# A graph network on one core: order of the setup's loads, fills and counts, and PSUM in place of SBUF for one layer's spread node rows

## The edit

In the setup, ScalarE's fills of `expand` wait until the three key loads have landed, and the last 48 of the 80 wait until the last tile row is computed (`s_ti`). SyncE's fills of `rec` move behind the node-first and tile stores. The piece counts go between the block masks of the first rounds (one count after each mask but the first) with an output buffer of their own, and the mask loop is written out. In the maximum layer the spread scans write to `ps_m` and the add reads them there; the carry to the next group is taken from there too. As `ps_m` also holds the messages, the next spread waits for their copy (`s_mv`) and follows the add in VectorE's order; ScalarE's next copy of node rows waits for the spread and no longer for the add.

```diff
--- before.py
+++ after.py
@@ -376,6 +376,7 @@
             below_in = sb_in(ctx, "below_in", [P, NB])
             sub_row = sb_in(ctx, "sub_row", [P, NB], I32)
             piece = sb_in(ctx, "piece", [P, PIECES, SUB], I32)
+            hits = sb_in(ctx, "hits", [P, 2, SUB], BF16)
             nfirst = sb_in(ctx, "nfirst", [P, NB])
             nnext = sb_in(ctx, "nnext", [P, NB])
             nnext_i = sb_in(ctx, "nnext_i", [P, NB], I32)
@@ -404,30 +405,35 @@
                     sp.dma_start(prevk, keyp[0:E].rearrange("(p c) -> p c", p=P)).then_inc(s_nb, 16)
                     sp.wait_ge(s_dv, 2)
                     sp.dma_start(startp.rearrange("(p c) -> p c", p=P), posf).then_inc(s_rows, 16)
+                    sp.wait_ge(s_nf, 1)
+                    sp.dma_start(firsts[0:NB * P, :].rearrange("(b p) c -> p (b c)", p=P), nfirst_i[:], allow_slow_non_contiguous=True).then_inc(s_nst, 16)
+                    sp.wait_ge(s_nst, 16)
+                    sp.dma_start(nnext_i[:], firsts[1:NB * P + 1, :].rearrange("(b p) c -> p (b c)", p=P), allow_slow_non_contiguous=True).then_inc(s_nn, 16)
+                    for c in range(NTS):
+                        a, b = 512 * c, min(NT, 512 * c + 512)
+                        sp.wait_ge(s_ti, c + 1)
+                        for o in range(2):
+                            sp.dma_start(tiles[o:o + 1, a:b], ti[0:1, c % 2, o, 0:b - a]).then_inc(s_tst[c % 2], 16)
                     sp.wait_ge(s_rm, 1)
                     places = rec.rearrange("(p r) c -> p r c", p=P)
                     for r in range(0, NG * T, RUN):
                         m = min(RUN, NG * T - r)
                         sp.dma_start(places[:, r:r + m, :], rinit[:, 0:m, :]).then_inc(s_rec, 16)
-                    sp.wait_ge(s_nf, 1)
-                    sp.dma_start(firsts[0:NB * P, :].rearrange("(b p) c -> p (b c)", p=P), nfirst_i[:], allow_slow_non_contiguous=True).then_inc(s_nst, 16)
-                    sp.wait_ge(s_nst, 16)
-                    sp.dma_start(nnext_i[:], firsts[1:NB * P + 1, :].rearrange("(b p) c -> p (b c)", p=P), allow_slow_non_contiguous=True).then_inc(s_nn, 16)
+                    sp.wait_ge(s_nn, 16)
+                    for q in range(2):
+                        at_least(sp, s_tst[q], 32 * ((NTS + 1 - q) // 2))
                     sp.wait_ge(s_rec, 16 * n_rec)
 
                 @block.scalar
                 def _(act):
                     filled = expand[0:E, :].rearrange("(p r) d -> p (r d)", p=P)
                     act.wait_ge(s_un, 1)
+                    act.wait_ge(s_k, 32)
+                    act.wait_ge(s_nb, 16)
                     for r in range(n_exp):
+                        if r == n_exp * 2 // 5:
+                            act.wait_ge(s_ti, NTS)
                         act.dma_start(filled[:, r * FILL:(r + 1) * FILL], unset).then_inc(s_exp, 16)
-                    for c in range(NTS):
-                        a, b = 512 * c, min(NT, 512 * c + 512)
-                        act.wait_ge(s_ti, c + 1)
-                        for o in range(2):
-                            act.dma_start(tiles[o:o + 1, a:b], ti[0:1, c % 2, o, 0:b - a]).then_inc(s_tst[c % 2], 16)
-                    for q in range(2):
-                        at_least(act, s_tst[q], 32 * ((NTS + 1 - q) // 2))
                     act.wait_ge(s_exp, 16 * n_exp)
 
                 @block.gpsimd
@@ -517,21 +523,26 @@
                     dve.tensor_copy(kk[:, :, 1], keys[0]).then_inc(s_kk, 1)
                     dve.wait_ge(s_kk, 2)
 
+                    def count_piece(b):
+                        dve.wait_ge(s_pc[b % PIECES], 16 * (b // PIECES + 1))
+                        at_least(dve, s_pu, b - 1)
+                        dve.tensor_scalar(hits[:, b % 2], piece[:, b % PIECES, :], node_id[:, b:b + 1], None, ALU.is_lt, ALU.add,
+                                          accum_out=below_in[:, b:b + 1]).then_inc(s_pu, 1)
+
                     for i in range(NR):
-                        def block_mask(j, u):
-                            at_least(dve, s_sum, j + (BR * i - 1))
-                            dve.tensor_scalar(mask[:, u], hi, iota_n[:, bass.ds(j + BR * i, 1)], None, ALU.is_equal).then_inc(s_m1, 1)
-                        by_two(dve, per[i], block_mask)
+                        for j in range(per[i]):
+                            b = BR * i + j
+                            at_least(dve, s_sum, b - 1)
+                            dve.tensor_scalar(mask[:, j % 2], hi, iota_n[:, b:b + 1], None, ALU.is_equal).then_inc(s_m1, 1)
+                            if b:
+                                count_piece(b - 1)
                         dve.wait_ge(s_sum, BR * i + per[i])
                         dve.tensor_tensor_scan(below[i][0:K3], ps_all[0:K3, 0:EPP], mask[0:K3, 0], 0.0, ALU.add, ALU.bypass).then_inc(s_tot, 1)
                         dve.wait_ge(s_tot, i + 1)
 
                     do = chain_on(s_sm)
-                    for b in range(NB):
-                        dve.wait_ge(s_pc[b % PIECES], 16 * (b // PIECES + 1))
-                        at_least(dve, s_pu, b - 1)
-                        dve.tensor_scalar(mask[:, b % 2, 0:SUB], piece[:, b % PIECES, :], node_id[:, b:b + 1], None, ALU.is_lt, ALU.add,
-                                          accum_out=below_in[:, b:b + 1]).then_inc(s_pu, 1)
+                    for b in range(NBLK - 1, NB):
+                        count_piece(b)
                     dve.wait_ge(s_pu, NB)
                     do(dve.scalar_tensor_tensor(nfirst[:], below_sub[:], float(SUB), below_in[:], ALU.mult, ALU.add))
                     dve.tensor_copy(nfirst_i[:], nfirst[:]).then_inc(s_nf, 1)
@@ -1274,6 +1285,7 @@
                 ps_t = ps_in(ctx, "m_ps_t", [P, 2, 512])
                 ps_m = ps_in(ctx, "m_ps_m", [P, 2048])
                 ps_f = ps_in(ctx, "m_ps_f", [P, 1024])
+                spread_rows = ps_m[:, 0:D * CW].rearrange("p (d c) -> p d c", c=CW)
                 flags_in = ps_f[:, 0:HD * CW].rearrange("p (d c) -> p d c", c=CW)
                 (s_w, s_wz, s_set, s_first, s_xv, s_F, s_Fm, s_R, s_car, s_z, s_zr, s_t, s_zT, s_msg, s_mv, s_S, s_cs, s_So) = (sem_in(ctx, "m_" + n) for n in (
                     "weights", "weights_zero", "edges_set", "first_rows", "node_rows_turned", "flags_spread", "flags_for_maxima", "node_rows_spread", "node_rows_carried",
@@ -1345,16 +1357,17 @@
                             dve.wait_ge(s_xv, g + 1)
                             dve.wait_ge(s_F, g + 1)
                             at_least(dve, s_car, g)
-                            dve.tensor_tensor_scan(Xv[q][:, 0:HD * CW], ps_f[:, 0:HD * CW], Xv[q][:, 0:HD * CW], 0.0, ALU.add, ALU.max)
-                            dve.tensor_tensor_scan(Xv[q][:, HD * CW:D * CW], ps_f[:, 0:HD * CW], Xv[q][:, HD * CW:D * CW], 0.0, ALU.add, ALU.max).then_inc(s_R, 1)
+                            at_least(dve, s_mv, g)
+                            dve.tensor_tensor_scan(ps_m[:, 0:HD * CW], ps_f[:, 0:HD * CW], Xv[q][:, 0:HD * CW], 0.0, ALU.add, ALU.max)
+                            dve.tensor_tensor_scan(ps_m[:, HD * CW:D * CW], ps_f[:, 0:HD * CW], Xv[q][:, HD * CW:D * CW], 0.0, ALU.add, ALU.max).then_inc(s_R, 1)
                             dve.wait_ge(s_R, g + 1)
-                            dve.tensor_copy(x3[1 - q][:, :, 0], x3[q][:, :, CB]).then_inc(s_car, 1)
+                            dve.tensor_copy(x3[1 - q][:, :, 0], spread_rows[:, :, CB]).then_inc(s_car, 1)
 
                         def add(g, k, r):
-                            dve.wait_ge(s_R, g + 1)
+                            dve.wait_ge(s_car, g + 1)
                             dve.wait_ge(s_g[k % 3], used(k, r, 3) * (16 * CB))
                             at_least(dve, s_zr, g)
-                            dve.tensor_tensor(z, Xv[k % 2].rearrange("p (d c) -> p c d", c=CW)[:, 1:CW, :], G[:, k % 3], ALU.add).then_inc(s_z, 1)
+                            dve.tensor_tensor(z, ps_m[:, 0:D * CW].rearrange("p (d c) -> p c d", c=CW)[:, 1:CW, :], G[:, k % 3], ALU.add).then_inc(s_z, 1)
 
                         def scan(g, k, r):
                             q = k % 2
@@ -1369,8 +1382,8 @@
 
                         def body(*at):
                             stage(scan, 1, NCB, *at, unroll=COLS_U)
+                            stage(add, 0, NCB, *at, unroll=COLS_U)
                             stage(spread, -1, NCB, *at, unroll=COLS_U)
-                            stage(add, 0, NCB, *at, unroll=COLS_U)
                         spread(0, 0, 0)
                         by_columns(dve, NCB, body, 1)
 
@@ -1411,7 +1424,7 @@
                         def node_part(g, k, r):
                             q = k % 2
                             act.wait_ge(s_e[q], used(k, r, 2) * 16)
-                            at_least(act, s_z, g - 1)
+                            at_least(act, s_R, g - 1)
                             settle(act)
```

## The computation

```python
edge_index = jnp.stack([src, dst])
h = jnp.maximum(_layernorm(x, axis=-1), 0.0)
x = x + _L0_gnn_ref(h, edge_index, edge_attr_16, ...)      # attention by target
h = jnp.maximum(_layernorm(x, axis=-1), 0.0)
x = x + _L1_gnn_ref(h, edge_index, ...)                    # maximum by target
...
def _L1_gnn_ref(x, edge_index, W1, b1, W2, b2):
    src, dst = edge_index[0], edge_index[1]
    x_i, x_j = x[dst], x[src]
    h = jax.nn.relu(jnp.concatenate([x_i, x_j - x_i], axis=-1) @ W1 + b1)
    out = jax.ops.segment_max(h @ W2 + b2, dst, num_segments=x.shape[0])
    return jnp.where(jnp.isfinite(out), out, jnp.zeros_like(out))
```

## The kernel as it stood

| | |
|---|---|
| time before, median of 2 runs | 23696.53 us (23687.62 to 23705.43) |
| the profiled execution: time, span | 23729.27 us, 23727.5 us |
| busy: GpSimd, VectorE, TensorE, ScalarE | 16160.3, 10675.2, 8267.3, 6494.6 us |
| setup's key loads issued; first key operation of VectorE | 27.5 us; 48.5 us |
| setup's first block mask; last operation | 149.6 us; 1302.3 us |
| DMA rate, 50 to 700 us; 800 to 1300 us | 423 to 428 GB/s; 0 |
| VectorE busy per 50 us, 800 to 1250 us (places) | 44.1 to 47.9 us |
| TensorE busy per 50 us there; granted clock | 30.5 to 33.5 us; 0.88 to 0.99 |
| GpSimd operations in 593 us, attention layer; maximum layer | 468; 447 to 453 |
| one group of the maximum layer: add starts, messages copied out of PSUM, maximum scan done, next add starts | 10014.2, 10029.7, 10037.6, 10060.1 us |
| GpSimd gathers beside that add and the next (others 0.94 to 1.00 us) | 2.66 us, 3.89 us |

### Its profile

The page is one execution under the profiler, slowest core; times in us unless marked ns, Lnnn a source line. Parts: engine busy times, 40 slices in busy tenths (PEclk is TensorE's granted clock), DMA queues, the critical chain, the costliest instruction groups (busy, mean ns, idle before and its releaser), DMA issues. The chain is left out here.

```text
span 23727.5 us, 309845 instructions
## 1 busy us (share of the span) xinstructions
PE 8267.3 (35%) x52022; PEld 6762.3 (29%) x52023; DVE 10675.2 (45%) x28947; ACT 6494.6 (27%) x15429; POOL 16160.3 (68%) x16650
## 2 busy tenths in 40 slices
PE   2431111111111111111111116888888753333334
PEld 1110000000000111111111115777787733333333
DVE  4744444444444322222222216777777554444445
ACT  0012222222222133333333323555555411111111
POOL 1057777777777477777777774777777527777773
PEclk7755555555555555555555557999999755555555
DMA  9223333333333122222222225777777823333333
GB/s 413 82 61 78 81 80 79 79 81 79 78 81 80 43 73 72 71 72 72 71 72 72 71 58 61 86 86 86 86 86 86 66 37 60 60 60 60 60 60 34
DMA packets 2547246, 1881.33 MB, mean 79 GB/s; under 512 B 1939077, under 2 KB 2190275, under 8 KB 2525087
## 3 DMA queue, kind: packets, MB, share of 16 engines
q1 hardware_dynamic: 1766148, 1106.93, 21.6%
q0 software_dynamic: 536736, 602.92, 15.8%
q10 hardware_dynamic: 244252, 170.38, 2.5%
HBM read 1244.80 MB, written 635.40 MB: 79 GB/s over the span
## 5 line engine op out<-in xcount | busy, mean ns | idle before, releaser
L1724 POOL DMA_INDIRECT H<-tab,a_rs x3520 | 3350.7, 952 | 1434.6 <-issue 970.7
L1994 POOL DMA_INDIRECT g_G<-tab,g_rs x3232 | 3065.4, 948 | 1364.6 <-issue 1000.9
L912 POOL DMA_INDIRECT PT<-tab,m_idx x3125 | 3209.2, 1027 | 955.1 <-issue 952.4
L891 POOL DMA_INDIRECT rec<-PT,posi x3125 | 3064.9, 981 | 952.9 <-issue 952.6
L912 POOL DMA_INDIRECT PT<-tab,t_idx x3125 | 2976.5, 952 | 957.8 <-issue 952.1
L1107 PE MATMUL t_ps_z<-t_w,t_eaT 128*128 128x512 f32 x1000 | 671.2, 826 | 5563.9 <-DVE ACC L1081 2789.4
L2075 PE MATMUL g_ps_a<-g_zr,g_oh 128*128 128x64 f32 x6464 | 1586.5, 427 | 2578.9 <-ACT g_zr L2056 2144.2
L2075 PEld LDWEIGHTS g_ps_a<-g_zr,g_oh 128*128 128x128 f32 x6464 | 1438.7, 327 | 2726.7 <-issue 1996.5
L1107 PEld LDWEIGHTS t_ps_z<-t_w,t_eaT 128*128 128x128 f32 x1000 | 265.7, 291 | 5987.9 <-issue 5984.8
L1042 DVE TENSOR_TENSOR t_ps_z<-t_ps_z,PT 128x1600 f32<-128x1600 f32 x125 | 229.1, 1833 | 3256.9 <-DMA PT<-tab,t_idx 3256.9
L2024 DVE TENSOR_TENSOR ACC<-ACC,g_ps_a 128x64 f32 x3232 | 715.5, 221 | 1925.7 <-DVE ACC L2024 1550.0
(11 more groups left out here) (423 smaller groups left out, 23574.2 us busy)
## 6 DMA issues: line engine op xcount, KB each, us to landing
PT<-expand SPq DMA_DIRECT2D x250, 800.0 KB, 4.5
rec<-H SPq DMA_DIRECT2D x88, 1640.0 KB
a_rs<-rec SPq DMA_DIRECT2D x880, 164.0 KB
a_row<-keyc SPq DMA_DIRECT2D x880, 128.0 KB
sums<-t_So SPq DMA_DIRECT2D x125, 850.0 KB
expand<-H ACTq DMA_DIRECT2D x80, 1250.0 KB
PT<-in_ea SPq DMA_DIRECT2D x625, 160.0 KB
maxima<-m_So SPq DMA_DIRECT2D x125, 800.0 KB
```

Source lines behind the costliest of these rows:

```text
L891: pool.indirect_dma_start(rec, bass.IndirectOffsetOnAxis(ap=self.posi[:, q, t:t + 1], axis=0), rbi[:, q, t, :], None).then_inc(self.s_sc[q ...
L912: pool.indirect_dma_start(G[:, q, c, :], None, table, bass.IndirectOffsetOnAxis(ap=idx[:, q, c:c + 1], axis=0)).then_inc(s_g[q], 16)
L1724: pool.indirect_dma_start(G[:, k, t, 0:D], None, tab3, bass.IndirectOffsetOnAxis(ap=rs[:, k, t, 1:2], axis=0)).then_inc(s_g[k], 16)
L1994: pool.indirect_dma_start(G[:, k, t, :], None, tab3, bass.IndirectOffsetOnAxis(ap=rs[:, k, t, 1:2], axis=0)).then_inc(s_g[k], 16)
```

## Timing with the edit

New time over old: 0.9741, so faster.

The changed kernel takes 23080.44 us (23078.46 to 23082.42, 2 runs) against 23696.53 us; the ratio is 0.9741, 95% interval 0.9723 to 0.976. That is 616 us less, within the stated range of 23050 to 23230 us.

The account below looks back on a forecast made before the run. VectorE was taken to set the setup's end and GpSimd's gathers the maximum layer's time. 23697 - 357 (setup) - 220 (maximum layer) = 23120 us, expected between 23050 and 23230 us; faster by over 2% 0.87.

Parts of the forecast that it names:

- The counts cost 399 us behind the masks: Setup, VectorE: piece counts moved between the masks remove 399 us behind them and add some 35 us.
- imperfect overlap: Setup: about 15 us added because counts and masks would not overlap perfectly.
- TensorE's clock: Setup: TensorE, some 70% busy beside masks and counts, should keep a high clock, as in the places; no size given.
- Keys ahead of the fills: Setup: loading the keys before the constant fills gives about 8 us.
- The late fills stay hidden: After the last tile row: 61 + 148 MB from near 415 us, over about 905 us, before the places end at 945 us.
- the sum: Whole kernel: 23697 - 357 (setup) - 220 (maximum layer) = 23120 us.
- GpSimd's excess: Maximum layer: gathers average 1027 ns against 952 ns; 75 ns x 3125 = 234 us should mostly go, -220 us.
- the attention layer's 952 ns: Mean gather time in the attention layer, against which the maximum layer's 75 ns excess per gather was sized.
- the discount of 14 us: Maximum layer: of the 234 us excess only 220 us was counted as gain, as it should "mostly go".
- The ring through `ps_m`: Maximum layer: add, hidden, messages, spread, maximum take about 25 us of a 44 us group; stretching to 50 us costs +490 us.
- The setup's miss of 13 us: Measured against the setup term: -399 + 35 - 8 + about 15, so -357 us.
- the allowance: Setup: the about 15 us added for imperfect overlap of counts and masks.

## Review

### Why the prediction was right

The prediction was 23120 us, a gain of 577 us, and 23080 us was measured, a gain of 616 us. The main cause has two parts. **In the setup, VectorE's 98 piece counts no longer stand behind the masks and wait 313 us for gathers held up by 250 MB of constant fills, and the setup ends at 932 us instead of 1302 us. In the maximum layer, VectorE's add no longer reads both operands from SBUF, which had stretched one GpSimd gather a group by 1.7 to 2.9 us; the layer takes 5517 us instead of 5767 us.** Point by point:

- *The counts cost 399 us behind the masks and would cost 35 us between them, plus 15 us for imperfect overlap.* Masks, scans and counts took 569 us before (149.6 to 718.8) and 198 us after (142.5 to 340.6), so the counts between the masks cost 27 us. They wait 0.0 us for pieces, 313 us before. The 15 us were not needed, and the masks' old wait for TensorE (44 us) is filled with counts, as assumed. TensorE's clock, forecast to stay high, was granted at 0.90 to 1.00 of full speed from 150 to 300 us. Which edit does it was found by undoing each. With the counts behind the masks but the fills still late, masks and counts took 296 us and the kernel 23181 us, 100 us of the gain lost. With the counts between the masks but all fills early, in one queue, they took 288 us, 87 us of that waiting for pieces. Either edit alone brought over 270 of the 371 us of this stretch.
- *Keys ahead of the fills, 8 us.* The first key operation moved from 48.5 to 41.4 us, the first block mask from 149.6 to 142.5 us: 7 us.
- *The late fills stay hidden: over at 905 us, with the places ending at 945 us.* They ran at 425 GB/s until about 904 us, then a remainder at 26 GB/s until about 916 us; the places ended at 927 us. The margin was 11 us, not 40 us: 11 us are the fills' later end, 13 us the setup that was faster than forecast, and 5 us a slip of the prediction, which took 1302 us, the end of the setup, for the end of the places, 1297 us. That the fills stay hidden was right, but by less than it looked.
- *A term that the sum lacked: the tables.* They took 69 us instead of 53 us. SyncE's queue now holds the tile stores behind the store and the load of the node firsts, and VectorE waits 19.8 us for a tile buffer. Against that the places took 486 us instead of 494 us; VectorE waited 19.5 us for TensorE there instead of 27.3 us, with the clock granted at 0.93 instead of 0.92 of full speed.
- *Also not seen: the late fills protect that small store.* With all fills early, through ScalarE's queue alone, the store of 12,544 4-byte elements on another queue held up its successor for 299 us instead of 35 us, and the kernel took 23440 us: nearly all of the setup's gain was gone, most of it in a single wait of 285 us for a tile store. The kernel before had the fills over by the time it stored the firsts, so its trace could not show this. While the fills ran, the trace has exactly as many packets on the store's queue as on the filling one, 9,779 each in 275 us, and they alternate one by one: every 4-byte element waits for a packet of the other queue, mostly a row of 13,120 bytes. At that pace the 12,544 elements would need about 353 us (an estimate); the fills ended first. The Trainium skill, DMA: Bandwidth & Descriptors, Queues, rings and completion order, says that each DMA engine serves its queues in turn, and that it drains a whole packet of some 9 to 17 descriptors from one before it switches. The turns agree with the trace; their length doesn't, as the packets alternate singly here.
- *One operand in PSUM ends GpSimd's excess, 220 of 234 us.* It ended all of it: the gathers went from 1027 to 948 ns, 79 ns x 3125 = 247 us, and the longest from 3.89 to 0.99 us. The term was sized too small by 30 us: the attention layer's 952 ns, taken as the floor, was not quite it, and the discount of 14 us was not needed. That it is the operand, not the new order of spread, copy and add, was shown by writing the spread rows to SBUF again with the order kept: 23331 us, 250 us of the gain lost, gathers at 1030 ns. Nor is it the add's length, 3174 ns before and 1825 ns after: an add of the attention layer takes 3180 ns, with one operand in PSUM, and no gather of that layer took over 999 ns. The Trainium skill, SBUF — State Buffer, Who interferes with whom, says that a VectorE instruction with two SBUF inputs contends with a GpSimd instruction that reads SBUF; the trace agrees, with 2.66 and 3.89 us instead of 0.95 us for the gather beside such an add, and no long gather where one input is in PSUM. Both long gathers ended about 0.8 us behind their add.
- *The ring through `ps_m` is about 25 us of a 44 us group.* From the add's start to the maximum scan's last copy it took 23.5 us (10000.5 to 10024.0 us), and the next add started at 10044.7 us. It never sets the pace: VectorE waits for gathers before every add.

The terms of the traces, 370 + 250 = 620 us, are near the 616 us measured. That close a sum is in part luck: the traced executions differ by 651 us, as the one of the kernel before was 33 us above its median. The parts alone, 254 us for the maximum layer and 365 to 369 us for the setup, give 619 to 623 us. The setup's miss of 13 us is the tables (+16), the places (-8) and the overlap (-22, of which 15 us is the allowance and 7 us the price of the counts), with 1 us of the keys; the maximum layer's is 30 us.

One run did not fit at first. With the setup's part alone the kernel took 23630 us, only 66 us less than before, though its trace had the setup and both target layers 373 us earlier. The rest was lost in the attention layer by source, 4857 us instead of 4566 us, with VectorE stalled up to 11.7 us at a time and 535 more instruction fetches. With a no-op added ahead of each spread in VectorE's code, and nothing else, it took 23338 us and the fetches were gone. So the setup is worth some 365 to 369 us, and the changed kernel, with 84 instruction packets, has it in full. That was luck: the prediction had no term for the place of the code, and 290 us more would have put the time far outside its range.

### What to carry to other kernels

Constant fills that nobody needs yet should start where the queues would otherwise idle. Here they cost nothing beside the places (486 us, 494 us without them), but beside the gathers of pieces they brought 87 us of waiting, and they held a store of tiny elements for as long as they lasted. Where GpSimd's issues set the pace, look at the longest of them (the tile view's maximum, not the mean) and at what VectorE does beside it; an operand moved to PSUM can be enough. When a total disagrees with a trace that shows the expected gains, compare the stretches that were not touched, and the instruction packets.

### What the hardware showed that was not expected

- **The place of code in memory seems to be worth about 290 us.** The same setup and the same layers took 23630 us with 619 packets on the instruction queue and 23338 us with 84, when only no-ops of VectorE stood ahead of a later loop. The long stalls come mostly before the first `a_z` of a group, up to 11.7 us each; they sum to 755 us against 186 us, part of it hidden. The Trainium skill, Runtime: NRT & Kernel Launch, Instruction fetch mechanics, says that code is fetched in blocks of 16 KiB and that a jump out of the two blocks held must wait for a fetch. The stalls and the packets of 8 KB agree; that this loop lay across three blocks no run here shows.
- **A strided operand costs less from PSUM.** The add with node rows read 104 bytes apart took 3174 ns from SBUF and 1825 ns from PSUM, 128x1600 each time. The Trainium skill, SBUF — State Buffer, has a note in its section on the DMA port swizzle that SBUF needs at least two hits in a 16-byte line for full bandwidth; a stride of 104 bytes gives one, and the trace agrees: the key comparison, with two contiguous int32 operands in SBUF, takes 3.41 us for 3125 elements, 1.09 ns each, and the strided add 1.98 ns each, the same with its other operand in PSUM (3180 ns in the attention layer). Here it cost nothing by itself, as VectorE waits for gathers anyway.
- **GpSimd's gathers also lengthened beside the masks.** Between bf16 masks that read and write SBUF a piece's gather took 1394 ns on average (94 of them, 144 to 335 us); with the counts put back behind the masks 94 of them took 945 ns. It stayed off the path: the counts wait 0.0 us for pieces.
